# A two-layer attention and mixture-of-experts kernel: chunks 6 and 7 routed inside the expert phase, the expert choice of part 1 spread through the last preparation chain, blocks with early tokens first, four result buffers

**Profile.** How to read it: one execution, slowest core, us unless ns; L and a number is a source line. 1 busy time by engine, 2 the same in 40 slices (tenths; PEclk the granted TensorE clock), 3 DMA queues, 4 the chain that set the end, 5 groups by cost and what they waited for, 6 DMA issues and landing times. The chain is left out here.

```text
span 817.9 us, 12163 instructions
## 1 busy us (share of the span) xinstructions
PE 641.7 (78%) x3942; PEld 350.3 (43%) x3942; DVE 518.1 (63%) x1340; ACT 406.9 (50%) x562; POOL 376.5 (46%) x414
## 2 busy tenths in 40 slices
PE   2337888988998887899976697975278999996991
PEld 1203332233453333444333243444266676664881
DVE  2566864456996557898459966475854774332685
ACT  0225766866766775567754454740012544343244
POOL 3397633424544443443322676702324147777511
PEclk9958888999999998999878797996568999999895
DMA  8133555400000000000000001100003123323332
GB/s 253 55 107 104 188 160 186 146 1 1 1 1 1 1 1 14 2 13 14 14 1 0 25 27 37 34 14 0 7 21 93 41 71 91 105 82 114 115 104 65
DMA packets 38126, 47.22 MB, mean 58 GB/s; under 512 B 8961, under 2 KB 35233, under 8 KB 37409
## 3 DMA queue, kind: packets, MB, share of 16 engines
q1 hardware_dynamic: 26976, 35.10, 14.2%
q0 software_dynamic: 4352, 9.05, 3.2%
q10 hardware_dynamic: 6736, 2.30, 1.2%
HBM read 35.29 MB, written 28.98 MB: 79 GB/s over the span
## 5 line engine op out<-in xcount | busy, mean ns | idle before, releaser
L781 ACT ACTIVATE prob<-ps_s 128x1024 f32<-128x1024 f32 x320 | 309.4, 1025 | 197.9 <-PE ps_s L1109 129.0
L1142 PE MATMUL ps_v<-prob,va 128*32 128x512 f32 x1152 | 173.1, 685 | 16.5 <-POOL prob L703 15.8
L1109 PE MATMUL ps_s<-qs,ks 32*128 32x512 f16 x576 | 106.5, 410 | 33.9 <-ACT prob L781 30.5
L916 DVE STREAM_TRANSPOSE sums<-ps_v 128x512 f32<-128x512 f32 x64 | 45.7, 714 | 86.3 <-PE ps_v L1136 44.1
L703 POOL TENSOR_SCALAR_AFFINE_SELECT prob<-prob 128x1024 f32<-128x1024 f32 x64 | 70.4, 1118 | 51.1 <-ACT prob L781 50.7
L1109 PEld LDWEIGHTS ps_s<-qs,ks 32*128 32x128 f16 x576 | 25.2, 92 | 146.7 <-ACT prob L781 97.5
L1349 POOL DMA_INDIRECT y_rows<-y,to_row x72 | 69.5, 966 | 37.0 <-issue 19.8
L1136 PE MATMUL ps_v<-prob,vd 128*128 128x256 f32 (+1 forms) x312 | 72.1, 384 | 17.3 <-DVE marked L936 17.2
L1371 ACT ACTIVATE gated<-ps_gu 128x512 f32<-128x512 f32 x52 | 31.0, 598 | 89.1 <-PE ps_gu L1565 67.4
L1136 PEld LDWEIGHTS ps_v<-prob,vd 128*128 128x128 f32 x312 | 59.3, 215 | 31.4 <-DVE prob L943 15.7
L1565 PE MATMUL ps_gu<-weights,rows_t 128*128 x144 | 68.0, 594 | 0.5 <-ACT rows_t L1376 0.5
(11 more groups left out here) (200 smaller groups left out, 1036.9 us busy)
## 6 DMA issues: line engine op xcount, KB each, us to landing
x_rows<-in_blank SPq DMA_DIRECT2D x8, 2112.0 KB, 9.4
rows<-x_rows SPq DMA_DIRECT2D x72, 66.0 KB, 2.1
chosen_y<-y_rows SPq DMA_DIRECT2D x8, 512.0 KB, 6.8
weights<-in_weights SPq DMA_DIRECT2D x1, 3456.0 KB, 13.6
marked<-in_hidden SPq DMA_DIRECT2D x4, 512.0 KB, 5.1
out<-result ACTq DMA_DIRECT2D x8, 256.0 KB, 2.3
r_in<-in_hidden SPq DMA_DIRECT2D x7, 256.0 KB, 2.8
y_rows<-y,to_row POOLq DMA_INDIRECT x72, 2.4
```

Of the source, the lines that this page charges most:

```text
L781: act.activation(probs_at(n, 0, SLOT_COLS), scores_at(n, 0, SLOT_COLS), ACT.Exp, scale=HD ** -0.5 / GAIN ** 2).then_inc(exped, 1)
L916: dve.transpose(sums[:].rearrange("p r b v -> p (r b v)"), ps_v[bank_of[q]][:].rearrange("p r q -> p (r q)")).then_inc(sums_turned, 1)
L1109: last = pe.matmul(scores_at(n, j * BANK, BANK).rearrange("p (r q) -> p r q", r=REP), ks[b % QUERY_BATCHES][rows, kt * P:(kt + 1) * P], qs ...
L1142: last = pe.matmul(bank[g * VW:(g + 1) * VW, :, :], va[b % VALUE_BATCHES][:, kt, g, :], probs_at(n + g // 2, g % 2 * BANK, BANK).rearrange ...
```

**Old kernel.**

| | us |
|---|---|
| median of 3 runs | 815.64 (811.75 to 817.01) |
| the profiled execution, its own time | 819.62 |
| its span in the profile | 817.9 |
| TensorE matmul busy | 641.7 (78%) |
| VectorE busy | 518.1 (63%) |
| ScalarE busy | 406.9 (50%) |
| GpSimd busy | 376.5 (46%) |

**Reference program.**

```python
x = _layernorm(x + attention(x))            # global, then local attention inside
...
shared = silu(xt @ sg_w.T) * (xt @ su_w.T) @ sd_w.T
probs = sigmoid(xt @ router_w.T + routing_bias)
topk_p, topk_idx = top_k(probs, 2)
topk_p = topk_p / sum(topk_p)
w = zeros((T, 8)).at[arange(T)[:, None], topk_idx].add(topk_p)
y = einsum('tei,ehi->teh', silu(xt @ wg) * (xt @ wu), wd)
out = _layernorm(x + shared + einsum('te,teh->th', w, y))
```

**Change tried.** In words:

1. LATE goes from 7 to 6: chunks 6 and 7 are both routed in the expert phase. The sum, the stats and the moments are of 8 tiles instead of 4 (steps n = 1 and 2), the power is one instruction for 8 columns, and the scaled tokens are made by 8 activations on ScalarE (`late_tokens`, step 3) instead of 4 VectorE operations. Tokens of chunk 6 are turned at n = 4, those of chunk 7 at n = 5; the logits of both are taken at n = 6 (before: n = 5, chunk 7 alone), and the exponential on ScalarE follows at n = 7 (before 6). The stages of the choice of part 2 move by a step: prob 7 to 8, totals 10 to 11, slot1 11 to 12; slot2 (which writes the index) stays at 12.
2. The choice of part 1 goes to +17 to +36 (steps 326 to 345) instead of +34 to +41 (343 to 350), in pieces between the stages of the last chain, and all 16 sends of part 1 are issued in the attention phase (steps 352 to 367).
3. In part 1, too, blocks with early tokens come first: 16 entries instead of 8 and some more small VectorE operations. EARLY_POSITIONS becomes 48, so EARLY_PAIRS 24.
4. GpSimd sends part 2's rows before send_y(6) instead of before send_y(2).
5. GATHERED_AT moves: chunks 0 to 3 at n = 34, 36, 37, 38 (before 37, 38, 39, 40), chunks 6, 4, 7, 5 at 46, 47, 48, 49 (before 47 to 50). END_AT follows: chunks 4 and 5 end at 48 and 50 (before 49 and 51).
6. Four result buffers, taken in the order of the results.

```diff
-EARLY_POSITIONS = SHARE_BEGINS[FINAL] + 2 * SHARE_TILES[0] + EXPERTS - 1 - SHARE_ENDS[0]
+EARLY_POSITIONS = SHARE_BEGINS[FINAL] + EXPERTS
-LISTS = tuple(EXPERTS * (2 if part == FINAL else 1) for part in range(SHARES))
-LATE = CHUNKS - 1
+LISTS = tuple(EXPERTS * (2 if part else 1) for part in range(SHARES))
+LATE = CHUNKS - 2
...
-SENT_INSIDE = 8
 INSIDE = [CHOOSE + SEND,
-          CHOOSE[:1] + [(34, "choose", "prob"), (34, "choose", "first"), (35, "choose", "second"), (35, "choose", "third"),
-                        (36, "choose", "weights"), (37, "choose_rank"), (38, "choose", "totals"), (38, "choose", "scan"),
-                        (39, "choose", "slots"), (40, "choose", "slot1"), (41, "choose", "slot2")]
-          + [(47 + i, "send", i) for i in range(SENT_INSIDE)]]
-ROUTE_AT = {0: 172, 1: 188, 2: 210, 3: 0, 4: 0, 5: 0, 6: 344}
+          CHOOSE[:1] + [(17, "choose", "prob"), (17, "choose", "first"), (20, "choose", "second"), (20, "choose", "third"),
+                        (26, "choose", "weights"), (28, "choose_rank"), (34, "choose", "totals"), (34, "choose", "scan"),
+                        (35, "choose", "slots"), (35, "choose", "slot1"), (36, "choose", "slot2")]
+          + [(43 + i, "send", i) for i in range(2 * SHARE_TILES[1])]]
+ROUTE_AT = {0: 172, 1: 188, 2: 210, 3: 0, 4: 0, 5: 0}
...
-        if part == FINAL:
-            step("early_left", dve.tensor_tensor, v["early_left"][:], v["early"][:], taken[:, 0:EXPERTS], ALU.subtract)
+        if part:
+            step("early_left", dve.tensor_tensor, v["early_left"][:], v["early"][:], v["avail"][:], ALU.min)
+            step("early_more", dve.tensor_tensor, v["early_left"][:], v["early_left"][:], taken[:, 0:EXPERTS], ALU.subtract)
             step("early_first", dve.tensor_scalar, fresh, v["early_left"][:], 0.0, None, ALU.max)
...
-           2: {"prob": 7, "first": 7, "second": 8, "third": 8, "weights": 8, "totals": 10, "scan": 10, "slots": 11, "slot1": 11,
+           2: {"prob": 8, "first": 8, "second": 9, "third": 9, "weights": 9, "totals": 11, "scan": 11, "slots": 11, "slot1": 12,
                "slot2": 12, "blocks": 13, "ends": 13, "starts": 14, "past": 14, "rows": 15, "experts": 15}}
-           for c in range(LATE)} | {LATE: LATE_AT}
-GATHERED_AT = {0: 37, 1: 38, 2: 39, 3: 40, 6: 47, 4: 48, 7: 49, 5: 50}
+           for c in range(LATE)} | {c: LATE_AT + c - LATE for c in range(LATE, CHUNKS)}
+LOGITS_AT = LATE_AT + 2
+GATHERED_AT = {0: 34, 1: 36, 2: 37, 3: 38, 6: 46, 4: 47, 7: 48, 5: 49}
...
-BEFORE_SEND = {2: 2}
+FINAL_SENDS = 6
+RESULTS = 4
...
-            dispatch(1)
             late_power()
             for m in range(PAIRS):
-                if m in BEFORE_SEND:
-                    dispatch(BEFORE_SEND[m])
+                if m == FINAL_SENDS:
+                    dispatch()
                 send_y(m)
...
             def normed(f):
+                place = results.index(f)
                 act.wait_ge(f_dve[f], nth(END, "shift"))
-                after(act, out_stored[f % 2], 16 * (f // 2))
+                after(act, out_stored[place % RESULTS], 16 * (place // RESULTS))
...
+            def late_tokens():
+
+                act.wait_ge(l_dve, nth(LATE_STEPS, "shift"))
+                for t in range(LATE_TILES):
+                    of = x[:, LATE * CT + t, :]
+                    act.activation(of, of, ACT.Identity, bias=l_shift[:, t:t + 1], scale=l_rstd[:, t:t + 1]).then_inc(l_tokens, 1)
...
+                if step == LATE_AT - 1:
+                    late_tokens()
                 for c in turned_at(step):
                     move_tokens(c)
-                if step == LATE_AT + 2:
+                if step == LOGITS_AT + 1:
                     act.wait_ge(l_dve, nth(LATE_STEPS, "logit"))
...
-                    norm(late_step(), x[:, late, :], CHUNKS)
+                    for t in range(LATE_TILES):
+                        late_step()(f"stats{t}", dve.bn_stats, l_stats[:, t, :], x[:, LATE * CT + t, :])
+                if n == LATE_BEGIN + 1:
+                    for t in range(LATE_TILES):
+                        late_step()(f"moments{t}", dve.bn_aggr, l_moments[:, t, :], l_stats[:, t, :])
+                    late_step()("var_eps", dve.tensor_scalar, l_rstd[:], l_moments[:, :, 1], LN_EPS, None, ALU.add)
                 if n == LATE_AT - 1:
-                    dve.wait_ge(l_rstd, 1)
-                    scale(late_step(), "token", x[:, late, :], x[:, late, :], CHUNKS)
-                if n == LATE_AT + 1:
+                    dve.wait_ge(l_powered, 1)
+                    late_step()("shift", dve.scalar_tensor_tensor, l_shift[:], l_moments[:, :, 0], -1.0, l_rstd[:], ALU.mult, ALU.mult)
+                if n == LOGITS_AT:
                     dve.wait_ge(l_logits, 1)
...
                 for c in turned_at(n):
-                    if c == LATE:
-                        pe.wait_ge(l_dve, nth(LATE_STEPS, f"token{CT - 1}"))
+                    if c >= LATE:
+                        pe.wait_ge(l_tokens, CT * (c - LATE + 1))
                     turn_tokens(c)
```

More of the change, by code:

```diff
@@ L103 @@
          "owners", "expert", "weights_at", "table", *(["clipped", "newly"] if part < FINAL else []),
-         *(["taken"] if 0 < part < FINAL else [])] for part in range(SHARES)]
+         *(["taken_first", "taken_rest"] if 0 < part < FINAL else [])] for part in range(SHARES)]
 LOCAL_OFFSETS = {3: [2], 4: [2], 5: [2, 6], 6: [2, 6], 7: [2, 6]}
@@ L250, in choose @@
     if stage == "starts":
-        step("start", dve.tensor_tensor, start[:, 0:entries + 1], st["origins"][int(part == FINAL)], taken[:, 0:entries + 1], ALU.add)
+        step("start", dve.tensor_tensor, start[:, 0:entries + 1], st["origins"][int(part > 0)], taken[:, 0:entries + 1], ALU.add)
         step("gap", dve.tensor_tensor, start[:, 0:entries + 1], start[:, 0:entries + 1], cum[:, ENDS - 1:ENDS + entries],
@@ L1199, in expert_phase @@
                                   for t in range(2 * pair, 2 * pair + 2)] + ["var_eps", "shift"])
-    LATE_STEPS = (["sum"] + [f"stats{t}" for t in range(CT)] + [f"moments{t}" for t in range(CT)]
-                  + ["var_eps"] + [f"token{t}" for t in range(CT)] + ["logit"])
+    LATE_TILES = (CHUNKS - LATE) * CT
+    LATE_STEPS = (["sum"] + [f"stats{t}" for t in range(LATE_TILES)] + [f"moments{t}" for t in range(LATE_TILES)]
+                  + ["var_eps", "shift", "logit"])
     with ExitStack() as ctx:
```

95 lines of the change are left out of this document (43 added, 52 removed).

**Outcome.** Run time went down by 1.4%.

The changed kernel takes 807.9 us (median of 5 runs, 801.22 to 813.45) against 815.64, 7.7 us less. The ratio so taken is 0.986 (95%: 0.981 to 0.991), about 11.4 us, which puts the time at 804.2. A repeat of the same file gave 0.984 (0.979 to 0.989).

The account below looks back on a forecast made before the run. TensorE bounds 640 to 744 us; the time to win lay in the last chain, expert-phase start, first-gather wait (GpSimd's backlog) and tail. -8.1 - 1.7 + 5.0 - 10.9 - 0.8 - 3.4 = -19.9 from 815.6 gave 795.7 us, range 788.5 to 805.

Parts of the forecast that it names:

- (a): Last preparation chain: choice of part 1 spread into VectorE's holes, first score of the last four tiles earlier, -8.1 us.
- (b): Attention phase: chunk 6 leaves it, so the first weighing no longer waits for its logits, -1.7 us.
- (c): Start of the expert phase: routing both late chunks there delays gate and up of n = 9, +5.0 us.
- (d): First gather: it lands in time for the first combine, so the wait and its lower clock go, -10.9 us.
- (e): Tail: one token turn leaves n = 45 and ScalarE's queue no longer waits for it, -0.8 us.
- (f): Result buffers: the last result starts when its shift is there, without waiting for a buffer, -3.4 us.
- Rival 3: Last chain: moved pieces overrun its holes and delay it, gain there only -4 us, time 800; chance 0.09.
- so they are hidden by 1.6 us: End of attention phase: part 1's 16 sends end at 603.7, phase near 605.3, so they cost nothing.
- Rival 4: Expert phase: gaps at its start put TensorE at 1.2 GHz and uneven steps hold it, about 825; chance 0.02.
- Rival 2: Start of the expert phase costs +9 or +10 us through ScalarE's queue and late VectorE, time 800 to 801; chance 0.13.
- Rival 1: First gather still late: TensorE waits 3 to 5 us at n = 34 or 36, time about 801; chance 0.12.
- signs of being wrong: VectorE waiting on a gather at 34 or 36, granted clock under 0.9 in routed steps, or attention ending after 609.

**Why the prediction was right in direction and wrong in size.**

From the mark, forecast and measured:

| step | forecast | measured |
|---|---|---|
| (a) and (b), to the first weighing | -9.8 | -8.5 |
| change of phase | 0 | +3.3 |
| (c) to n = 9 | +5.0 | +6.9 |
| (d) to n = 41 | -10.9 | -10.6 |
| (e) to the last shift | -0.8 | -1.0 |
| (f) to the last result | -3.4 | -3.4 |
| closing | 0 | +2.7 |
| sum | -19.9 | -10.6 |

**(a), (b).** The sum was 1.3 us too good. In the choice, two products and a group of three scans ran 0.9 to 1.0 us longer each beside GpSimd (0.17 us for each product and 0.74 for the three scans, when alone); the value move came 1.5 us later from the mark than before (17.91 against 16.45). By the Trainium skill (SBUF — State Buffer, Who interferes with whom) a VectorE instruction with two SBUF inputs and a GpSimd instruction that reads SBUF exclude each other for the whole instruction, and the later one waits; the rows agree to 0.02 us. I had weighed its short form and set 0.4 us against it, outside the sum, the excess of the one slow row, where I should have taken the length of the GpSimd instruction that each small operation meets. Rival 3, that each overrun delays the chain, is here at part of its price. My split between the steps was wrong as well: undone alone, the spread of the choice gives 2.4 us at the score and chunk 6's leaving 3.9; I had put 8.1 under the heading of the choice. At the first weighing they give 2.4 and 5.8, of the 8.5.

**The step that failed: (b)'s "so they are hidden by 1.6 us".** First, the cover wasn't there. VectorE's end of the phase came where I had it (from the mark 52.12 us, forecast 605.3 - 553.13 = 52.2), but the sends began 1.4 us later than forecast (31.75 instead of 583.5 - 553.13 = 30.4) and took 21.2 us instead of 20.2 (three took 1.33 us instead of 0.96; my own had 20.71 us for 16), so they ended 0.8 us behind it. Second, and more, GpSimd isn't through with its last send: 4.0 us of drain follow, 4.8 in all, and fewer sends inside took 4.83 us out of the change of phase. I wrote that the start "waits by the difference" and priced the end of the last send only. The net loss in the table is 3.3, since from the first weighing to VectorE's end the phase won another 1.5 us (-8.5 to -10.1): of its groups of ten weighings the last two took 1.98 us each instead of 2.50 and 3.73, and the first 3.78 instead of 3.08.

**(c)** was 1.9 us short. I had the gap (3.8 us forecast, 3.77 measured) and left out what the clock costs behind it: 0.72 granted from 631 to 637, product 3.15 us. Rival 4's mechanism is here, at one product's size; it did not hold on, with 1.00 from 640 on. My sum also took it as given that the late step must come at n = 4. One step later, the end comes 4.5 us sooner. Rival 2 had this step at +9 to +10; it was on its side, not at its size.

**(d)** was right in place, mechanism and size. With eight y sends put behind the row sends the wait and the +11.7 us come back. Rival 1 is refuted in the changed kernel, and it is true that there is no slack: the sum had gather and VectorE meet at T + 73.7, and they met to 0.03 us. That nothing came to stand between them was luck as much as reckoning.

**(e), (f)** were right as times of VectorE and ScalarE, and (f) brought nothing to the span. It is the other step that failed: its sum put nothing between the last result and the end. The end is GpSimd's last power plus 0.083 us for each of its DMAs of the phase: the power moved by -9.97 from the mark and eight DMAs fewer are -0.66, together -10.6, which is the whole gain. The view that I called the tail ended with the last row of the timeline; between it and the span's end (815.0 to 817.9) stood two things, the store and the drain, and I took the first for both. Also the price was right by what seems the wrong cause: the numbering of the buffers, by the subtraction above, not their number.

**The signs.** As forecast, the key move starts 4.2 us behind the end of the split, the first combine doesn't wait, the gap ahead of n = 5 is there, and no result of the last three waits for a store; the first score comes 6.7 us earlier instead of 8. But two of the signs of being wrong came as well. GpSimd ended the attention phase at 609.00 us and TensorE began the next at 609.29, where VectorE alone was near 605 (604.17). And the granted clock was 0.72 in the routed step n = 5. The time stayed in the range although 3.3 and 2.7 us were lost at places that had no term, and 1.3 and 1.9 us more by (a), (b) and (c): all the large misses went one way, and the range was wide enough for them by less than 1 us.

**What to carry to other kernels.**

A phase has an end for each engine, and for GpSimd it is not its last visible instruction: count its indirect DMAs and look for queue waits ("PEq", "POOLq") at the first rows of the next phase, and for the stretch between the last row and the end of the span. Before moving work into a chain's holes, look at what GpSimd does in these holes; a VectorE operation of 0.2 us with both inputs in SBUF costs there what is left of GpSimd's instruction, and one with a single input was held in the same way here. And when work is moved behind a boundary, price the gap with the clock behind it (here 3.15 us instead of 1.88 for one product), and ask if one step later costs anything: here it was free, and worth 4.5 us.

**What of the hardware was not expected.**

GpSimd's drain grows with the number of indirect DMAs that it issued in the phase, 0.082 to 0.084 us each, over 40, 44, 48, 88, 92 and 96 of them (3.33, 3.67, 4.00, 7.26, 7.59 and 7.92 us), in two phases. It isn't the landing of the data: in the changed kernel GpSimd issues its last y send at 760.91 us, over 30 us ahead of this drain. What the engine does in it no run shows, and whether direct DMAs from GpSimd count wasn't tried.
